# Shared tiles of a mixture of experts: five ahead of the expert lists and three behind, in place of six and two

### What is the reference?

```
x = x + 0.5 * _L0_ffn_ref(_layernorm(x), ...)      # mixture 1
x = x + _L0_attn_ref(_layernorm(x), ...)           # recurrent mixer
x = x + 0.5 * _L0_ffn_ref(_layernorm(x), ...)      # mixture 2
x = x + 0.5 * _L1_ffn_ref(...); x = x + _L1_attn_ref(...); x = x + 0.5 * _L1_ffn_ref(...)

# _L0_ffn_ref: 8 experts, the 2 best of each token, and one shared MLP for all tokens
shared = new_gelu(xf @ Wfc_s + bfc_s) @ Wproj_s + bproj_s
topk_p, topk_i = top_k(softmax(xf @ Wr), 2)        # normalized to sum 1
for e in range(8):
    routed += (new_gelu(xf @ Wfc[e] + bfc[e]) @ Wproj[e] + bproj[e]) * gate[:, e:e+1]
return shared + routed
```

### What does the change do?

`AHEAD` falls from `TILES - 2` = 6 to `TILES - 3` = 5, so that the lists start four steps sooner and three shared tiles stand behind them. On VectorE the first of the three is added to x ahead of `sums_next`, the second between `sums_next` and `rest_next`, as before.

```diff
-        AHEAD = TILES - 2
+        AHEAD = TILES - 3
         NBLK = TILES + LISTED
         STEPS = NBLK * HC
         SHARED = AHEAD * HC
...
             finish(LAST_LIST)
+            for k in range(LAST_LIST + 1, NBLK - 2):
+                finish(k)
             sums_next()
-            for k in range(LAST_LIST + 1, NBLK - 1):
-                finish(k)
+            finish(NBLK - 2)
             rest_next()
             finish(NBLK - 1)
```

### Where does the old version spend its time?

One profiled execution on the slowest core, in us unless ns is written; L12 is line 12 of the kernel. 1 busy time (PEld: TensorE's weight loads), 2 busy tenths in 40 slices (PEclk: granted clock), 3 DMA queues, 4 the chain that ended last, 5 costly groups with the idle time before them and its releaser, 6 DMA issues.

```text
span 1100.3 us, 16233 instructions
## 1 busy us (share of the span) xinstructions
PE 992.8 (90%) x4744; PEld 699.7 (64%) x4744; DVE 823.5 (75%) x2327; ACT 637.3 (58%) x1265; POOL 641.7 (58%) x751
## 2 busy tenths in 40 slices
PE   5898989997989999999996998999995689999996
PEld 5455877774656776777774655777763456666663
DVE  7786887756877887887787496777755689998762
ACT  2445667764556766666663335777764446666633
POOL 5006556444998988986665006555444877775440
PEclk9999999998999999999997999999997899999999
DMA  8496767750000000000002005777740100110000
GB/s 267 172 388 217 230 216 230 242 152 24 18 10 15 15 13 15 13 13 1 1 1 58 20 1 172 237 248 239 238 142 18 34 24 20 30 30 10 11 15 24
DMA packets 63495, 105.26 MB, mean 96 GB/s; under 512 B 7888, under 2 KB 42192, under 8 KB 63376
## 3 DMA queue, kind: packets, MB, share of 16 engines
q1 hardware_dynamic: 54320, 85.60, 23.7%
q0 software_dynamic: 9088, 18.63, 6.0%
HBM read 79.29 MB, written 26.87 MB: 96 GB/s over the span
## 4 chain that ended last, share of the span: by engine, by line
PE 48%; POOL 22%; DVE 15%; issue 11%; ACT 3%; DMA 1%; POOLq 0%; SPq 0%; DVEq 0%; ACTq 0%; another core or an unknown queue 0%
PE bank L208 5%; POOL head_rstd L1380 4%; POOL wr L679 3%; POOL got L679 3%; PE bank L456 3%; PE bank L458 3%; PE bank L475 3%; PE bank L457 3%; PE bank L473 3%; PE bank L474 3%; PE bank L1194 2%; PE bank L1160 2%; PE bank L1200 2%; PE bank L454 2%; PE bank L1154 2%
## 5 line engine op out<-in xcount | busy, mean ns | idle before, releaser
L623 POOL DMA_INDIRECT spare_all<-xs,list_row x156 | 161.3, 1034 | 214.0 <-DVE list_row L787 94.6
L859 DVE TENSOR_TENSOR hid_lo<-hid,hid_hi 128x512 fp32r<-128x512 f32 (+1 forms) x184 | 111.9, 610 | 70.1 <-ACT hid L560 35.0
L559 ACT ACTIVATE hid_hi<-bank,b_up_of 128x512 fp32r<-128x512 f32 (+1 forms) x138 | 86.8, 629 | 54.1 <-PE bank L458 32.7
L560 ACT ACTIVATE hid<-bank,b_up_of 128x512 f32<-128x512 f32 (+1 forms) x184 | 113.2, 625 | 6.2 <-PE bank L467 2.9
L1273 ACT ACTIVATE gate_b<-bank,head_rstd 128x128 f32<-128x128 f32 x256 | 73.1, 369 | 72.5 <-POOL head_rstd L1380 72.5
L679 POOL DMA_INDIRECT got<-ys,y_slots x80 | 84.0, 1050 | 43.3 <-issue 30.8
L208 PEld LDWEIGHTS bank<-ident,spare_all 128*128 128x128 f32 x476 | 60.3, 149 | 66.0 <-issue 58.7
L208 PE MATMUL bank<-ident,spare_all 128*128 128x128 f32 x476 | 77.8, 287 | 18.8 <-DVE spare_all L402 15.3
L456 PE MATMUL bank<-xh,wr 128*128 128x512 f32 (+1 forms) x184 | 77.5, 421 | 13.9 <-issue 6.7
L560 ACT ACTIVATE hid<-bank,cols_sb 128x512 f32<-128x512 f32 x64 | 44.0, 687 | 74.6 <-PE bank L454 57.9
L1380 POOL TENSOR_TENSOR head_rstd<-head_var,neg_half 128x4 f32<-128x4 f32 x64 | 78.4, 1225 | 5.3
(11 more groups left out here) (325 smaller groups left out, 2674.3 us busy)
## 6 DMA issues: line engine op xcount, KB each, us to landing
wr<-wq SPq DMA_DIRECT2D x92, 512.0 KB
wq<-wr SPq DMA_DIRECT2D x16, 512.0 KB, 6.1
ys<-spare_all SPq DMA_DIRECT2D x32, 256.0 KB
got<-in_w_mlp SPq DMA_DIRECT2D x8, 512.0 KB, 5.9
xs<-spare_all SPq DMA_DIRECT2D x16, 256.0 KB, 2.3
spare_all<-xs,list_row POOLq DMA_INDIRECT x156
out_x<-X SPq DMA_DIRECT2D x8, 256.0 KB, 2.3
ys<-in_x SPq DMA_DIRECT2D x1, 1920.0 KB
```

The lines of the kernel that those rows point to most:

```text
L560: nc.scalar.activation(hid[:, n % HC, 0:w], bank[up_bank(n)][:, 0:w], ACT.Gelu_apprx_tanh, bias=bias).then_inc(s["gelu_done"], 1)
L623: g.indirect_dma_start(out=xin[:, j % XIN, b], out_offset=None, in_=xs, in_offset=bass.IndirectOffsetOnAxis(ap=list_row[:, n:n + 1], axis=0))\
L859: v.tensor_tensor(hid_lo[:, q, 0:w], hid[:, n % HC, 0:w], hid_hi[:, q, 0:w].bitcast(F32), ALU.subtract).then_inc(s["lo_done"], 1)
```

### How fast was the old version?

| | before |
|---|---|
| time, median of 3 runs | 1104.5 us (1103.49 to 1106.4) |
| the profiled execution: time | 1102.08 us |
| its span | 1100.3 us |
| mean granted clock of PE | 0.971 |
| PE busy | 992.8 us (90%) |
| VectorE busy | 823.5 us (75%) |
| ScalarE busy | 637.3 us (58%) |
| GpSimd busy | 641.7 us (58%) |

### What was expected?

Bound taken: each mixture's wait for its first list and, at its end, for the next stage's gathers. Mixture 1 +2 and mixture 2 +1 make +3 us, less about 1 for the clock: 1106.5 us, 1102 to 1112 in 8 of 10 cases.

### What happened to the run time?

The edit cost 1.7% of the run time.

The kernel became slower: 1122.99 us (median of 10 runs, 1117.87 to 1125.83) against 1104.0 us before (1100.24 to 1107.19). The ratio is 1.0171, 95% interval 1.0147 to 1.0194. The profiled execution took 1123.5 us, its span 1121.8 us.

What follows compares the result with a forecast made beforehand.

Steps and rivals of the forecast that it cites:

- Start of mixture 1: Before list 0 of mixture 1: list still starts near 90.4 us, TensorE's idle grows from 3.15 to about 10 us, gain 0.
- End of mixture 1: Behind mixture 1's lists: the extra tile fills TensorE's 5.73 us idle and overruns by about 1 us.
- Start of mixture 2: Before mixture 2's first list: start near 670.2 instead of 673.71, -3.5 us; slow matmuls and later gathers may take 1.5, leaving -2.
- End of mixture 2: Behind mixture 2's lists: 6.9 us of passes less 3.9 us idle, so 3 us overrun delay the next stage.
- a colder clock at the start: At the start, a colder clock adds 1 us, counted in mixture 1's term of about +2 us.
- a tail without idle keeps the clock: Behind the lists, a tail without idle keeps its clock, which takes about 1 us off the sum.
- The slower way that was named: Both mixtures' first-list gathers come too late, second start gives nothing, whole overrun stays: about 1111 us; slower overall had chance 0.38.

### Why was the prediction wrong?

The forecast was 1106.5 us, 1102 to 1112; it took 1122.99. The main cause of the 19 us: the moved tile was worth nothing where it was taken away and is paid for where it was put, and at the new place of the lists VectorE's fixed program order makes early work wait behind late data. That order cost in two places: `tab`, the table of which expert's weights a list loads, is written behind the wait for list 0's gathered rows, and the adds of the next stage's first tile stand behind the add of a shared tile. The runs split the loss in two nearly equal parts: with both orders undone the time went from 1122.99 to 1113.55 us (ratio to the kernel before 1.0171 to 1.0081), and with the shared MLP of the eighth tile, the third one behind the lists, left out as well the ratio went from 1.0081 to 0.9986.

- **Start of mixture 1, forecast: nothing moved reaches the queue of the weights, so list 0 still starts near 90.4 us.** This step failed. The load of the weights waits for `tab`, and VectorE now writes `tab` behind the wait for list 0's gathered rows: at 92.56 in place of 82.50 us, with list 0 at 97.32 in place of 90.42. With the tables written ahead of that step it started at 90.12 us again, so the late start comes from the order. The Trainium skill (PSUM — Partial Sum Buffer, Engine vs sequencer instructions) says that the queues of ScalarE, VectorE and GpSimd are strict FIFO; the trace agrees, with VectorE idle for 9.17 us while the tables could have been written. Had the program been read for what else stands in the step that becomes the last one ahead of the lists, the 6.9 us were there to see. That a tile less ahead gains nothing was right: with both orders undone list 0 still started at 91.93.
- **End of mixture 1, forecast: the tile fills the idle time and overruns by about 1 us.** The tail grew by 2.4 us, and by 1.5 us with both orders undone. The size was near, in part by luck. The idle 5.73 us, a wait for ScalarE, were not all room: with both orders undone PE still idled 1.9 us in this tail. The clock, which the forecast had counted elsewhere, gave 2.0 us back (below).
- **Start of mixture 2, forecast: list 0 can start 3.5 us sooner, of which slow first matmuls and later gathers take 1.5, so 2 us gained.** This step failed too, though a 2.0 stands in the measurement: from `list_row`, which tells the gathers their rows, to list 0 it took 11.72 us in place of 13.70. That number is luck. The rows were at hand 3.4 us behind the issue of list 0's fourth gather (680.92 to 684.29) and not the 2 of the forecast, which took most of its 1.5 away before any slow matmul. Then PE, which had idled 6.36 us for the rows, ran the first 10 us of the lists at a granted clock of 0.73 in place of 1.00; the second list's rows were turned 0.55 us later behind `list_row` than before, and the lists took 1.9 us longer. The gain was about 0.
- **End of mixture 2, forecast: 3 us of overrun.** It was 6.3 us, and 5.3 us with both orders undone; the term was mis-sized. The sum took both idle spells of PE, 2.22 and 1.67 us, as room. Only the spell just ahead of the turn of the next stage's first tile was room for a tile of 6.9 us: 6.9 - 2.2 = 4.7; the other spell, a wait for ScalarE's step, came back (0.79 and 0.56 us in the run with both orders undone).
- **The order of the adds was not weighed at all.** After the change VectorE stands idle for 10.78 us ahead of the shared tile's add in the tail of mixture 2. In the kernel before, the next stage's adds started 1.6 us behind the issue of the last gather; by that, the rows were at hand for about the last 5.7 us of the idle time, and the adds start 6.3 us late. Yet with that order undone alone the time fell only from 1122.99 to 1119.84 us (ratio 1.0134, 1.0086 to 1.0182, which overlaps the change's own): PE, which ends the shared tiles' passes 25.3 us behind the first of them in place of 18.1, hides most of it and then idles 1.22 us. What the order costs stays open: 3.2 us by these medians, 5.2 us between the medians with the tables already moved (1118.72 to 1113.55 us), and 0.8 and 0.9 us in the two tails between the traces of those two runs.
- **Forecast: a colder clock at the start costs 1 us, and a tail without idle keeps the clock, 1 us back.** Both showed, the second twice as large. From 50 us to the lists of mixture 1 the granted clock was 0.83 after the change and 0.96 before; what that cost was not separated. In the tail of mixture 1 PE before ran the last 5.49 us up to the turn of the next stage's first tile at 0.55, behind its 5.73 us of idle, and six shared passes took 4.74 us; after the change the clock there was 1.00 and they took 2.74. Then 1.5 us were lost again at the mixer's start, at 0.83 in place of 1.00, and about 2 us at the start of mixture 2 (above).
- **The slower way that was named, gathers too late for the early lists in both mixtures, so that the second start gives nothing:** the second start gave nothing, but by the clock; PE did not idle in the first 10 us of either mixture's lists.

What stays open: the share of the adds' order; 5.1 us at the end of the mixer, where the same work ran at a granted clock of 0.69 in place of 0.93 for 10 us, which the forecast had left as it was and which no run shows to come from the change; 3.4 us within the lists in the run with only the tables moved; and 3.5 us behind mixture 2 between the runs with and without the eighth tile's shared MLP.

### What carries over to other kernels?

Work that is moved to fill idle time must fit the idle time that stands right ahead of the waited-for instruction, and the place it leaves must really start sooner: here the first list waited for its rows and weights, so 13.8 us of passes could be left out ahead of the lists of the two mixtures without a gain that the runs could measure (ratio 0.9986, 0.9963 to 1.001). A start that comes sooner behind an idle engine can be spent again by the clock: 2.0 us were, here. When a count shifts one sequence of steps against another, list for every in-order engine which waits now stand ahead of which producers; one step of overlap, not a longer sum of work, cost 6.9 us. Leaving the moved work out altogether is a cheap experiment that prices both ends at once.

### What did the runs show of the hardware that was not expected?

The handover from the mixer to mixture 2 has the same instructions in all kernels, and took one of two lengths: 65.61 us before, 65.42 with the adds' order undone, 65.52 with both undone, 65.44 without the eighth tile, but 70.69 after the change and 70.73 with only the tables moved. In the first 10 us the granted clock is 0.50 in all of them, the lower of the two levels, behind an idle spell of PE of about 3.5 us; in the next 10 us it is 0.93 to 0.96 in the four short ones and 0.67 to 0.69 in the two long ones. The order of the work within the stretch does not tell them apart. The two long ones are the two kernels that keep the shared tile's add ahead of the next stage's adds, but that order acts over 300 us earlier, and with one profiled execution of each kernel the traces cannot tell a cause from chance. So these 5 us are not laid to the change; the medians of many runs carry the verdicts. The Trainium skill (TensorE: Matmul & The Clock Gate, Part 1: The HAM clock gate) says that the activity window behind the clock runs freely and does not start with the kernel. That would let equal work meet it at different points, but no run here shows it.

Engines also stood for some us, past the moment when what they wait for by the program was there, with the mark "remote": VectorE 2.9 us at its first add behind the lists of mixture 2 after the change (PE done at 841.75, start 844.62). ScalarE stood 4.24 us in the run with the adds' order undone and 4.71 us in the tail of mixture 1 before, of which at least 1.6 and 2.7 us lie behind the end of PE's passes. Such spells stand near the ends of the mixtures in every trace; what they wait for was not tried.
